# Four layers on one core: step tables, preparation, expert scatters, turn-back and output buffers changed together

## Chip, cores, metric

The kernel runs on one core of a Trainium2 chip. The metric is the device time of one execution in microseconds (us), the median of the runs shown. TensorE does the matrix products, VectorE (DVE), ScalarE (ACT) and GpSimd (POOL) the rest, SyncE (SP) issues most of the DMAs; DMAs issued by ScalarE and GpSimd stand in queues of their own.

## What is computed

Sixteen sequences of 512 tokens with 128 channels go through four layers. After each one its result is added to its input and layer-normalised:

```
x = layernorm(x + rwkv6_attention(x))   # token shift, low-rank mixes, decayed linear attention, group norm, gate
x = layernorm(x + prototype_moe(x))     # V = x Wv + bv; 8 experts of 32 wide, top 2 of a normed score, dense
x = layernorm(x + min_gru(x))           # z, h~ = x Wz, x Wh; h = scan of (1 - z) h + z g(h~)
x = layernorm(x + capacity_moe(x))      # 8 experts of 512 wide, top 2, at most N*2/8 tokens each, gelu
```

## The kernel before

**Preparation.** SP loads the packed parameters (`par`), the masks and row 0. TensorE makes seven small products of parameters (ending at line 695). VectorE clears buffers and derives constants (lines 1038 to 1082); its helper `setup` lets each instruction raise a semaphore and then waits for it, so that no instruction starts before the one ahead of it is done.

**Row loop.** One sequence is a row. The first three layers and the routing of the fourth are cut into steps of five stages, `mix`, `wkv`, `ffn`, `gru` and `pick`; each engine has a table of (stage, step, lag) written out by hand, and works through it once per turn, doing in turn i the step of row i - lag. `pipeline` writes five turns at the start and four at the end out, and loops over the rest. So several rows are under way at a time, and the order in a table, with the waits on semaphores inside the steps, sets the order of the work on each engine. Names that the prediction uses: `mix 0` and `mix 1` make `dx` and `x_mixed`; `mix 2` to `mix 7` the five mixes, whose sums `mixed` GpSimd finishes in its steps `mix 4` to `mix 8` (line 1340); `mix 16` is the gate's product; `wkv 0` to `wkv 6` are the levels of the attention, each TensorE products (line 757), `att` and `key` on VectorE; `wkv 9` makes `state` and `wkv 10` uses it (line 801); `wkv 13` is the group norm's root, `wkv 18` makes `gn_rows` and turns it on TensorE (line 807); `wkv 20` is the output product (lines 813, 816); `wkv 21` layer norm 1's variance and root (`ln_var`, `ln_rstd`, lines 1174 and 1334). `ffn 1`, `ffn 2` and `ffn 4` make the router's scores, with GpSimd's root `rc` (128x32) in `ffn 2` and a short one in `ffn 5`; `ffn 6` norms them; `ffn 9` to `ffn 11` are the weights' transposes and the expert products; `ffn 12` is layer norm 2's variance and root. `gru 0` to `gru 3` make the scan and `gru_y`, `gru 5` layer norm 3's root, `gru 6` and `gru 7` the logits, `pick 0` finds the best two (`chosen`), `gru 9` counts ranks, `gru 11` the slots, and in `gru 16` GpSimd scatters the row's tokens into `slots_in` by eight indirect DMAs (line 1383). All roots are GpSimd's, all go through line 1334.

**SP in the row loop.** In each turn it loads `x_in` (`mix 0`, waits until the row before is mixed), `x_res` (`wkv 7`) and writes zeros over a sixteenth of `parts` (`mix 2`); in the first two rows also four times 1 MB of empty slots over `slots_in`.

**Experts.** 32 tiles of 512 slots, four per expert. For tile g, TensorE does four groups `up` of three products each (lines 366 to 368), transposes tile g + 1 in (line 330), turns the result of tile g - 2 back (`turn_back`, line 346) and does the twelve products `down` of tile g - 1 (lines 337 to 339). ScalarE does gelu, the rounded copies and `down_t`; VectorE `low`, `take_tile` and `gated_rows`, which writes `tile_out` (line 446); GpSimd scatters `tile_out` into `parts` by four indirect DMAs (line 482). `turns` writes the first and the last pair of experts out and loops over the two between.

**Last stage.** Per row SP loads two parts of each token, GpSimd adds them (line 506) and takes the root of the variance (line 516), VectorE does the statistics (lines 528 to 543), ScalarE scales into `y_out` (line 562; two buffers) and issues the store itself (line 566).

Of the kernel before, what the change touches and what calls it, by code (L numbers as in the profile page):

```python
# [15 lines left out]
ALU = mybir.AluOpType  # L16
# [4 lines left out]
AX_X = mybir.AxisListType.X  # L21

P = 128
T = 512
B = 16
SUB = T // P
HEADS, HS = 2, 64
RANK = 32
# [8 lines left out]
DEEP = 4  # L37
EPS = 1e-5
# [21 lines left out]
def build_network(nc, x_t, params, masks, experts, out):  # L60
    with ExitStack() as ctx:
# [19 lines left out]
        def p(name, lo=0, hi=None, parts=P):  # L81
# [155 lines left out]
            " last_rstd_ready shift_ready y_out_ready out_stored0 out_stored1")  # L237
# [30 lines left out]
        y_out = sb("y_out", [P, 2, SUB, P])  # L268
# [9 lines left out]
        out_stored = (sem["out_stored0"], sem["out_stored1"])  # L278
# [42 lines left out]
        def experts_pe(pe):  # L321
# [36 lines left out]
            def turn(pair, first, final):  # L358
                for u in range(tiles_turn):
# [4 lines left out]
                    for m in range(KT):  # L364
                        past(pe, sem["act_ready"], (g - 1) * KT + m + 1)
# [5 lines left out]
                    if not (first and u <= 1):  # L371
                        turn_back(g - 2, b)
# [47 lines left out]
        def experts_dve(dve):  # L420
# [28 lines left out]
            def turn(pair, first, final):  # L449
                for u in range(tiles_turn):  # L450
                    g, b = pair * tiles_turn + u, u % 2
                    low(g, b, 0)
# [3 lines left out]
                    if not (first and u <= 1):  # L456
                        gated_rows(g - 2, b, (u - 2) % tiles_turn)
# [14 lines left out]
        def experts_pool(pool):  # L472
# [3 lines left out]
            def turn(pair, first, final):  # L476
# [9 lines left out]
            turns(pool, E1 // 2, turn)  # L486
# [68 lines left out]
        def last_act(act):  # L555
            def turn(quad, first, final):
                for n in range(DEEP):
                    row, s = quad * DEEP + n, n % 2
                    act.wait_ge(sem["shift_ready"], row + 1)
                    past(act, out_stored[s], (quad * 2 + n // 2) * 16)  # L560
# [8 lines left out]
            for s in range(2):  # L569
                act.wait_ge(out_stored[s], 16 * (B // 2))  # L570
# [10 lines left out]
            (MIX, 0, 0), (WKV, 7, 1), (MIX, 2, 0),  # L581
        )
        PE_ORDER = (
            (FFN, 9, 4), (MIX, 16, 2), (FFN, 10, 4), (WKV, 1, 2), (WKV, 18, 3), (FFN, 11, 4), (WKV, 2, 2),
            (WKV, 20, 3), (FFN, 12, 4), (MIX, 2, 1), (FFN, 13, 4), (WKV, 3, 2), (GRU, 0, 4), (WKV, 21, 3),
            (WKV, 4, 2), (GRU, 1, 4), (MIX, 3, 1), (FFN, 0, 3), (WKV, 5, 2), (MIX, 4, 1), (FFN, 1, 3),
            (FFN, 3, 3), (WKV, 6, 2), (MIX, 5, 1), (MIX, 6, 1), (GRU, 4, 4), (FFN, 5, 3), (WKV, 7, 2),
            (MIX, 7, 1), (WKV, 8, 2), (WKV, 9, 2), (MIX, 8, 1), (WKV, 10, 2), (GRU, 6, 4), (MIX, 9, 1),
            (MIX, 11, 1), (MIX, 13, 1), (WKV, 0, 1), (GRU, 9, 4),
# [432 lines left out]
        def _(dve):  # L1022
# [32 lines left out]
            for n in range(4):  # L1055
                rows = slice(n * RANK, (n + 1) * RANK)
                setup(v.tensor_copy(lora_bz[rows, n, :], p("lora_b")[rows]))
# [426 lines left out]
```

## Time and profile before

| | |
|---|---|
| median of three runs | 1116.61 us (1114.16 to 1117.16) |
| profiled execution | 1124.32 us, its span 1122.5 us |
| TensorE busy | 902.4 us, 80% of the span |
| VectorE busy | 797.9 us, 71% |
| GpSimd busy | 609.5 us, 54% |
| ScalarE busy | 562.0 us, 50% |
| granted TensorE clock, mean | 0.899 |

Shares of busy time are means over stages that differ; the rows further down are read stage by stage. Times in them are counted from the first instruction. In square brackets stands how long the engine was idle ahead of an instruction and what ended that.

### The profile page before, as it was taken

To read this page: it belongs to the slowest core of one execution; us is meant where nothing else is said; L and a number is where in the kernel's file an instruction comes from. 1 tells how busy PE (TensorE), PEld (TensorE's weight loads), DVE (VectorE), ACT (ScalarE), POOL (GpSimd) and SP (SyncE) were. 2 spreads that over 40 slices of the span, in tenths; PEclk is the share of its full clock that TensorE was granted. 3 is DMA by queue.
4 is the path that set the end of the run, shared out by engine and by line. 5 is a ranking of instruction groups with operands and counts; after the bars stand their busy time and mean duration, and the time that the engine had idled before them with its cause. 6 is when DMAs were issued, how large, how long until landed. Compare 5 with 4: busy or idle time off the path is not lost. (4 is left out here: it accounts for less than half of the span.)

```text
span 1122.5 us, 23331 instructions
## 1 busy us (share of the span) xinstructions
PE 902.4 (80%) x7952; PEld 598.9 (53%) x7952; DVE 797.9 (71%) x2141; ACT 562.0 (50%) x1436; POOL 609.5 (54%) x500
## 2 busy tenths in 40 slices
PE   3678899989899999898899998774529999999400
PEld 1345555655555556565556565543317888888300
DVE  4347788798888888878988887634126777777275
ACT  0234454454463554545545545523218888888235
POOL 0124157476575584565755845634422666666685
PEclk8899999899999999899999998956559999999855
DMA  9961101101101011011011010100011233332185
GB/s 201 173 76 32 36 11 49 47 19 47 40 26 47 17 39 54 12 47 44 21 47 37 26 50 1 64 9 3 9 36 53 87 99 98 103 107 69 42 287 162
DMA packets 48466, 68.20 MB, mean 61 GB/s; under 512 B 6390, under 2 KB 31296, under 8 KB 48288
## 3 DMA queue, kind: packets, MB, share of 16 engines
q1 hardware_dynamic: 31776, 48.40, 17.6%
q0 software_dynamic: 8192, 14.97, 4.1%
q10 hardware_dynamic: 8448, 4.20, 1.2%
q8 instruction: 27, 0.44, 0.2%
q14 instruction: 23, 0.19, 0.1%
HBM read 31.49 MB, written 38.01 MB: 62 GB/s over the span
## 5 line engine op out<-in xcount | busy, mean ns | idle before, releaser
L482 POOL DMA_INDIRECT parts<-tile_out,tile_dest x128 | 137.3, 1073 | 95.6 <-issue 64.7
L1383 POOL DMA_INDIRECT slots_in<-x_rows,slot_scatter x128 | 139.5, 1090 | 50.2 <-issue 50.2
L1334 POOL TENSOR_TENSOR ln_rstd<-ln_var,powers 128x4 f32<-128x4 f32 x48 | 47.7, 1004 | 192.5 <-DVE ln_var L1233 180.8
L1340 POOL TENSOR_TENSOR mixed<-mixed,x_in 128x512 f32<-128x512 f32 x80 | 93.9, 1190 | 67.2 <-DVE mixed L1096 67.0
L436 DVE TENSOR_TENSOR act_low<-act_h,act_high 128x512 fp32r<-128x512 f32 x128 | 85.4, 688 | 54.3 <-ACT act_high L386 54.3
L1136 DVE COPY_PREDICATED att<-mask,wkv_banks 128x512 f32<-128x512 uint32 x112 | 81.0, 723 | 27.8 <-PE wkv_banks L757 27.1
L1334 POOL TENSOR_TENSOR rc<-rc_sq,powers 128x32 f32<-128x32 f32 x16 | 87.3, 5458 | 22.9 <-DVE rc_sq L1190 22.9
L757 PEld LDWEIGHTS wkv_banks<-recep,key 64*64 64x64 f32 x3072 | 56.9, 139 | 71.4 <-issue 69.7
L757 PE MATMUL wkv_banks<-recep,key 64*64 64x64 f32 x3072 | 69.1, 229 | 20.9 <-DVE key L1126 15.5
L386 ACT CAST act_high<-act_h 128x512 fp32r<-128x512 f32 x128 | 76.0, 623 | 0.0
L715 PE MATMUL mix<-lora,lora_bz 128*128 128x512 f32 x128 | 67.1, 628 | 1.2 <-ACT lora L898 1.2
L1096 DVE SCALAR_TENSOR_TENSOR mixed<-mix,par,dx 128x512 f32<-128x512 f32 x80 | 59.6, 747 | 10.9 <-PE mix L715 10.7
L1334 POOL TENSOR_TENSOR gn_rstd<-gn_var,powers 128x8 f32<-128x8 f32 x16 | 26.7, 1669 | 58.0 <-DVE gn_var L1163 58.0
L405 ACT ACTIVATE act_h<-wkv_banks,expert_par 128x512 f32<-128x512 f32 x64 | 43.1, 689 | 28.0 <-PE wkv_banks L368 28.0
L337 PE MATMUL tail<-act_high,w_high 128*128 128x512 f32 x128 | 53.0, 414 | 0.0
L339 PE MATMUL tail<-act_high,w_low 128*128 128x512 f32 x128 | 50.4, 393 | 0.0
L338 PE MATMUL tail<-act_low,w_high 128*128 128x512 f32 x128 | 49.9, 390 | 0.0
L898 ACT ACTIVATE tanh_z<-gru,small 128x512 f32<-128x512 f32 x16 | 11.0, 687 | 75.4 <-PE gru L868 75.4
L562 ACT ACTIVATE y_out<-y_rows,shift,last_rstd 128x128 f32<-128x128 f32 x64 | 26.3, 482 | 41.6 <-DVE shift L543 27.9
L405 ACT ACTIVATE act_h<-ffn,expert_par 128x512 f32<-128x512 f32 x64 | 44.6, 698 | 0.0
L898 ACT ACTIVATE att_off<-wkv_banks 64x512 f32<-64x512 f32 x16 | 9.5, 592 | 63.0 <-PE wkv_banks L767 63.0
L1126 DVE TENSOR_TENSOR key<-key,total 128x256 f32<-128x256 f32 x96 | 40.3, 420 | 0.0
(270 smaller groups left out, 2562.9 us busy)
## 6 DMA issues: line engine op xcount, KB each, us to landing
slots_in<-empty_slot SPq DMA_DIRECT2D x8, 1040.0 KB, 22.6
tile_in<-slots_in SPq DMA_DIRECT2D x32, 260.0 KB, 2.7
parts<-no_output SPq DMA_DIRECT2D x16, 512.0 KB, 3.6
part_in<-parts SPq DMA_DIRECT2D x16, 512.0 KB, 4.5
expert_par<-experts SPq DMA_DIRECT2D x8, 514.5 KB, 4.4
x_in<-x_t SPq DMA_DIRECT2D x16, 256.0 KB, 2.7
x_res<-x_t SPq DMA_DIRECT2D x16, 256.0 KB, 2.8
out_dram<-y_out ACTq DMA_DIRECT2D x16, 256.0 KB, 2.9
```

The costliest lines, as they stand in the source:

```text
L337: mm(down_bank[:, :], w2_of(w_high, s, k), act_high[:, b, k, :], start=(k == 0), stop=False)
L386: nc.scalar.copy(act_high[:, b, m, :], act_h[:, b, m, :]).then_inc(sem["act_high_ready"], 1)
L405: nc.scalar.activation(act_h[:, b, m, :], up_banks[m][:, :], ACT.Gelu, bias=b1_of(s, m)).then_inc(sem["act_ready"], 1)
L436: v.tensor_tensor(act_low[:, b, m, :], act_h[:, b, m, :], act_high[:, b, m, :], ALU.subtract).then_inc(sem["act_split_ready"], 1)
L482: nc.gpsimd.indirect_dma_start(parts, bass.IndirectOffsetOnAxis(ap=tile_dest[:, u, r:r + 1], axis=0), tile_out[:, b, r, :], None, bounds_c ...
L715: mm(ps[:, :], lhs, rhs, start=True, stop=True).then_inc(sem["miu_ps"], 1)
L757: last = mm(by_head[q * 64:q * 64 + 64, h, c, :], key[h * 64:h * 64 + 64, tok], right[h * 64:h * 64 + 64, tok], start=True, stop=True)
L1096: stt(mixed[:, f, :], (mix0, mix1)[f % 2][:, :], p("lam", f, f + 1), dx[:, :], ALU.add, ALU.mult).then_inc(sem["mixed_part"], 1)
L1136: v.copy_predicated(att[:, :, :, :], mask[:, step, :].unsqueeze(1).unsqueeze(1).to_broadcast([P, HEADS, SUB, 64]), by_head).then_inc(sem[" ...
L1334: return g.tensor_tensor(out, in_, powers[:, which, 0:n], ALU.pow)
L1340: g.tensor_tensor(mixed[:, f, :], mixed[:, f, :], x_in[:, 1:T + 1], ALU.add).then_inc(sem["mixed_ready"], 1)
L1383: g.indirect_dma_start(slots_in, bass.IndirectOffsetOnAxis(ap=slot_scatter[:, n * SUB + c:n * SUB + c + 1], axis=0), x3_rows[:, n, c, :], ...
```

## The change

Five things are edited together.

1. **Tables.** The five tables are replaced. Their steps are the same; each table starts at another step, most lags are one lower, SP's are higher for `x_res` and the zero fill, and some steps change places.
2. **Preparation.** Most VectorE instructions there raise their semaphore without a wait behind them (`free`); explicit waits stand ahead of the few that read an earlier result, and of the last one. Memsets stand ahead of the wait for the parameters, instructions that read TensorE's products at the end.
3. **Expert scatters.** GpSimd's turns are one loop over four pairs, with no turn written out.
4. **Turn-back.** TensorE turns tile g - 2 back ahead of the third `up` group instead of behind the transposes, and VectorE does `gated_rows` at the head of a tile.
5. **Output.** `y_out` has four buffers instead of two, and four semaphores.

```diff
                     for m in range(KT):
+                        if m == 2 and not (first and u <= 1):
+                            turn_back(g - 2, b)
                         past(pe, sem["act_ready"], (g - 1) * KT + m + 1)
...
                         transpose_tile(g + 1, 1 - b)
-                    if not (first and u <= 1):
-                        turn_back(g - 2, b)
...
+                    if not (first and u <= 1):
+                        gated_rows(g - 2, b, (u - 2) % tiles_turn)
                     low(g, b, 0)
                     low(g, b, 1)
                     if not (final and u == tiles_turn - 1):
                         take_tile(g + 1, 1 - b, (u + 1) % tiles_turn)
-                    if not (first and u <= 1):
-                        gated_rows(g - 2, b, (u - 2) % tiles_turn)
...
-            turns(pool, E1 // 2, turn)
+            with pool.Fori(0, E1 // 2) as pair:
+                turn(pair)
...
-                    row, s = quad * DEEP + n, n % 2
+                    row, s = quad * DEEP + n, n % OUTS
                     act.wait_ge(sem["shift_ready"], row + 1)
-                    past(act, out_stored[s], (quad * 2 + n // 2) * 16)
+                    past(act, out_stored[s], quad * (DEEP // OUTS) * 16)
...
         SP_ORDER = (
-            (MIX, 0, 0), (WKV, 7, 1), (MIX, 2, 0),
+            (WKV, 7, 3), (MIX, 0, 1), (MIX, 2, 3),
         )
         PE_ORDER = (
-            (FFN, 9, 4), (MIX, 16, 2), (FFN, 10, 4), (WKV, 1, 2), (WKV, 18, 3), (FFN, 11, 4), (WKV, 2, 2),
-            (WKV, 20, 3), (FFN, 12, 4), (MIX, 2, 1), (FFN, 13, 4), (WKV, 3, 2), (GRU, 0, 4), (WKV, 21, 3),
-            (WKV, 4, 2), (GRU, 1, 4), (MIX, 3, 1), (FFN, 0, 3), (WKV, 5, 2), (MIX, 4, 1), (FFN, 1, 3),
-            (FFN, 3, 3), (WKV, 6, 2), (MIX, 5, 1), (MIX, 6, 1), (GRU, 4, 4), (FFN, 5, 3), (WKV, 7, 2),
-            (MIX, 7, 1), (WKV, 8, 2), (WKV, 9, 2), (MIX, 8, 1), (WKV, 10, 2), (GRU, 6, 4), (MIX, 9, 1),
-            (MIX, 11, 1), (MIX, 13, 1), (WKV, 0, 1), (GRU, 9, 4),
+            (WKV, 20, 2), (FFN, 11, 3), (WKV, 2, 1), (FFN, 12, 3), (MIX, 2, 0), (FFN, 13, 3), (WKV, 3, 1),
+            (MIX, 3, 0), (WKV, 21, 2), (GRU, 0, 3), (WKV, 4, 1), (FFN, 0, 2), (GRU, 1, 3), (WKV, 5, 1),
+            (FFN, 1, 2), (MIX, 4, 0), (MIX, 5, 0), (WKV, 6, 1), (MIX, 6, 0), (FFN, 3, 2), (WKV, 7, 1),
+            (MIX, 7, 0), (FFN, 5, 2), (GRU, 4, 3), (WKV, 8, 1), (WKV, 9, 1), (MIX, 8, 0), (GRU, 6, 3),
+            (WKV, 10, 1), (MIX, 9, 0), (MIX, 11, 0), (MIX, 13, 0), (GRU, 9, 3), (WKV, 0, 0), (FFN, 9, 2),
+            (WKV, 18, 1), (MIX, 16, 0), (FFN, 10, 2), (WKV, 1, 0),
         )
...
         DVE_ORDER = (
-            (WKV, 2, 2), (FFN, 12, 4), (WKV, 21, 3), (FFN, 13, 4), (WKV, 3, 2), (WKV, 4, 2), (MIX, 3, 1),
-            (GRU, 1, 4), (GRU, 2, 4), (WKV, 5, 2), (FFN, 1, 3), (MIX, 4, 1), (GRU, 3, 4), (FFN, 2, 3),
-            (WKV, 6, 2), (MIX, 5, 1), (WKV, 7, 2), (MIX, 6, 1), (GRU, 5, 4), (MIX, 7, 1), (FFN, 4, 3),
-            (WKV, 9, 2), (FFN, 6, 3), (GRU, 7, 4), (PICK, 0, 4), (WKV, 13, 2), (FFN, 8, 3), (MIX, 0, 0),
-            (WKV, 18, 2), (WKV, 0, 1), (FFN, 10, 3), (FFN, 11, 3), (WKV, 1, 1), (GRU, 11, 4), (GRU, 12, 4),
-            (WKV, 19, 2), (MIX, 1, 0), (MIX, 20, 1),
+            (FFN, 6, 3), (PICK, 0, 4), (WKV, 13, 2), (FFN, 8, 3), (WKV, 18, 2), (GRU, 11, 4), (WKV, 0, 1),
+            (FFN, 10, 3), (WKV, 19, 2), (FFN, 11, 3), (GRU, 12, 4), (MIX, 0, 0), (WKV, 1, 1), (MIX, 1, 0),
+            (WKV, 21, 2), (FFN, 12, 3), (WKV, 2, 1), (MIX, 20, 1), (FFN, 13, 3), (WKV, 3, 1), (MIX, 3, 0),
+            (WKV, 4, 1), (WKV, 5, 1), (FFN, 1, 2), (GRU, 1, 3), (MIX, 4, 0), (FFN, 2, 2), (MIX, 5, 0),
+            (WKV, 6, 1), (GRU, 2, 3), (GRU, 3, 3), (WKV, 7, 1), (MIX, 6, 0), (MIX, 7, 0), (GRU, 5, 3),
+            (FFN, 4, 2), (WKV, 9, 1), (GRU, 7, 3),
         )
         POOL_ORDER = (
-            (GRU, 5, 4), (FFN, 5, 3), (MIX, 5, 1), (GRU, 10, 4), (MIX, 6, 1), (MIX, 7, 1), (MIX, 8, 1),
-            (WKV, 13, 2), (FFN, 12, 3), (WKV, 21, 2), (GRU, 16, 4), (MIX, 4, 0), (FFN, 2, 2),
+            (WKV, 21, 2), (FFN, 12, 3), (GRU, 16, 4), (MIX, 4, 0), (MIX, 5, 0), (FFN, 2, 2), (MIX, 6, 0),
+            (GRU, 5, 3), (FFN, 5, 2), (MIX, 7, 0), (GRU, 10, 3), (WKV, 13, 1), (MIX, 8, 0),
         )
...
+            def free(ins):
+                steps[0] += 1
+                ins.then_inc(sem["setup_dve"], 1)
+
...
-            setup(v.memset(att[:, :, :, :], 0.0))
+            free(v.memset(att[:, :, :, :], 0.0))
...
             dve.wait_ge(sem["masks_in"], 16)
+            dve.wait_ge(sem["setup_dve"], steps[0])
             v.memset(small[:, 9:10], 0.0).then_inc(sem["setup_done"], 1)
```

ScalarE's table changes in the same way: `wkv 19` and `ffn 9` stand ahead of `mix 14`, `wkv 20` ahead of `ffn 11`, `mix 2` and `wkv 21` ahead of `gru 0`, `ffn 0` ahead of `gru 1`.

## Rows read from the trace of the kernel before

**Rows 1.** Busy time by stage: stretch, length, PE, PEld, DVE, ACT, POOL, clock, DMA, GB/s.

```profile
835.80:1052.50 216.70, 209.36 (x1024) 171.26 (x1024) 152.95 (x294) 173.92 (x295) 128.04 (x119) 0.99 0.29 84
...
1065.80:1122.50 56.70, 0.00 (x0) 0.00 (x0) 37.09 (x176) 26.35 (x64) 39.41 (x32) 0.50 0.71 222
```

**Rows 2.** The same view for two periods of the row loop.

```profile
391.40:435.30 43.90, 41.26 (x433) 25.57 (x434) 37.61 (x101) 22.18 (x68) 27.14 (x21) 0.96 0.12 36
435.30:482.00 46.70, 42.91 (x434) 26.33 (x434) 37.80 (x101) 22.35 (x69) 27.13 (x21) 0.93 0.11 34
```

**Rows 3.** Timeline of the start: start and length in us, engine, line, operation.

```profile
9.09 0.17 DVE L1046 COPY dest<-par 128x8 f32<-128x8 f32 x1 [5.02 <-DMA par<-params]
...
12.34 0.36 PE L695 MATMUL mix<-par 128*128 128x1 f32 x2
...
17.74 0.69 DVE L1087 TENSOR_TENSOR dx<-x_in 128x512 f32<-128x512 f32 x1
...
36.15 0.69 PE L757 MATMUL wkv_banks<-recep_u,key 64*64 64x64 f32 x32
...
41.57 0.69 DVE L1087 TENSOR_TENSOR dx<-x_in 128x512 f32<-128x512 f32 x1 [11.64 <-DMA x_in<-x_t]
```

**Rows 4.** Timeline of SP's DMA issues at the start.

```profile
3.07 22.93 SPq L649 DMA_DIRECT2D slots_in<-empty_slot  x4
31.45 1.73 SPq L641 DMA_DIRECT2D x_in<-x_t  x1
...
86.46 0.33 SPq L654 DMA_DIRECT2D x_res<-x_t  x1
```

**Rows 5.** Timeline of TensorE while the zero fill runs.

```profile
69.39 0.74 PE L789 MATMUL tail<-value,att_off 128*64 128x64 f32 x10 [3.56 <-issue]
```

**Rows 6.** Timeline of GpSimd in one period of the row loop.

```profile
391.78 1.98 POOL L1334 TENSOR_TENSOR ln_rstd<-ln_var,powers 128x4 f32<-128x4 f32 x2 [9.90 <-DVE ln_var L1233]
...
404.85 1.11 POOL L1340 TENSOR_TENSOR mixed<-mixed,x_in 128x512 f32<-128x512 f32 x1
407.14 5.46 POOL L1334 TENSOR_TENSOR rc<-rc_sq,powers 128x32 f32<-128x32 f32 x1 [1.18 <-DVE rc_sq L1190]
...
424.19 1.65 POOL L1334 TENSOR_TENSOR gn_rstd<-gn_var,powers 128x8 f32<-128x8 f32 x1 [3.01 <-DVE gn_var L1163]
```

**Rows 7.** Timeline of VectorE in the same period and into the next.

```profile
404.66 1.86 DVE L1253 SCALAR_TENSOR_TENSOR gru_y<-hidden,x 128x512 f32<-128x512 f32 x1
...
412.64 0.22 DVE L1194 TENSOR_REDUCE rc_sum<-rc 128x8 f32<-128x64 f32 x1 [0.76 <-POOL rc L1334]
...
416.12 0.98 DVE L1205 TENSOR_TENSOR rc_norm<-rc_cen,rc_rstd 128x64 f32<-128x64 f32 x1
...
423.71 0.22 DVE L1319 TENSOR_TENSOR chosen<-hot 128x64 f32<-128x64 f32 x1
...
435.49 0.16 DVE L1233 TENSOR_SCALAR ln_var<-ffn 128x4 f32<-128x4 f32 x1 [0.36 <-PE ffn L674]
```

**Rows 8.** Timeline of GpSimd, VectorE and TensorE at the end of the experts.

```profile
1045.00 1.16 POOL L482 DMA_INDIRECT parts<-tile_out,tile_dest  x1 [2.08 <-issue]
...
1045.23 0.68 DVE L446 TENSOR_TENSOR tile_out<-gru,tile_gate 128x512 f32<-128x512 f32 x1
...
1047.60 0.66 PE L346 MATMUL gru<-par,down_t 128*128 128x128 f32 x4 [0.78 <-ACT down_t L391]
...
1063.58 0.97 POOL L482 DMA_INDIRECT parts<-tile_out,tile_dest  x1 [0.30 <-issue]
```

**Rows 9.** ScalarE in the last stage: its waits (us, times, longest), its last row.

```profile
ACT y_out L562 <- DMA out_dram<-y_out: 13.7, 11, 3.0
...
1118.08 1.65 ACT L562 ACTIVATE y_out<-y_rows,shift,last_rstd 128x128 f32<-128x128 f32 x4 [0.51 <-DMA out_dram<-y_out]
```

**Rows 10.** Timeline of GpSimd in the last stage: the root of two rows.

```profile
1084.03 1.02 POOL L516 TENSOR_TENSOR last_rstd<-last_var,powers 128x4 f32<-128x4 f32 x1 [0.29 <-DVE last_var L539]
...
1086.49 1.02 POOL L516 TENSOR_TENSOR last_rstd<-last_var,powers 128x4 f32<-128x4 f32 x1 [0.20 <-DVE last_var L539]
```

## What the change should do to the time

> **What bounds the kernel now.** I read the busy time by stage first, then the same view for single periods of the row loop, then the instructions of each engine in one period with the idle time ahead of them, and last the end of each stage. There are four stages: a short preparation, the row loop to about 836 us, the experts, where TensorE is busy 209 of 217 us, and the last layer norm, where TensorE is idle and GpSimd (39 of 57), VectorE (37) and ScalarE (26) share the work [rows 1].
>
> In the row loop a busy TensorE (41.3 of 43.9 us) is not quite the bound. The row whose period is 43.9 holds a stretch at half clock, and the next one, with twice as much of it later in the row, takes 46.7 [rows 2]. So part of TensorE's work has slack and another part has none. What has none is a ring through three engines. GpSimd takes the roots of layer norms 2 and 1 (1.98), issues eight scatters, adds one `mixed`, stands 1.18 for VectorE, and takes the long root `rc` (5.46) [rows 6]. VectorE stands 0.76 for that root, then works almost without a break to `chosen` at 423.93; TensorE goes from there through FFN steps 9 to 12, until `ln_var` at 435.49 starts GpSimd's next round [rows 7]. A shorter row must shorten this ring.
>
> **The change part by part**, against the profiled execution: 1124.3 us, its span 1122.5 and 1.8 around it. That is 0.7% over the median of 1116.6, so a sum in it is scaled by 0.993.
>
> **Preparation and first rows.** VectorE's work on the parameters runs from 9.09 to 17.74, where `dx` of row 0 starts [rows 3]: 34 instructions, nearly all waiting for the one before. Four memsets now come before the parameters land, and what needs no product runs unchained; I estimate 3 us for it, so TensorE's last setup product, done at 12.70 [rows 3], decides. Behind it stand six instructions and a wait, 1.7 as I add them up. `dx` then starts at 14.4: **-3.3**. Bounds: 0, if the waits cost nothing, and -5.0, if nothing stood behind the products.
>
> The new SP order also moves the zero fill two rows later, so that `x_in` of row 1 no longer stands behind 4 MB of it. In the trace that load is issued at 31.45, and VectorE stands 11.64 us until 41.57 [rows 3, 4]. Issued 3.3 earlier it has 5.4 us to land before TensorE's first level (end 36.84, now 33.5 [rows 3]) wants VectorE anyway; the first `att`, which followed that `dx` at 42.2, then runs at 33.6. That is 8.6 with the 3.3 inside, so **-8.6** for both. The eight zero-fill DMAs are moved past `x_in` and `x_res` on SP. Each burst of four holds SP's queue for 22.9 us [rows 4] and would now run from about 58 to 81, ahead of `x_res` of row 1. That load is issued at 86.46 in the trace [rows 4], so it would go 3 us later than it could, and TensorE takes it some 36 us on; the second burst stands the same way ahead of `x_res` of row 2, and the first scatter into the zeroed slots comes some 25 us after it. So the cover holds for data. It is thin for TensorE's program: in the old flood TensorE once stood 3.56 for no semaphore [rows 5]. That stall may go and others may come under the new floods: 0, bounds -3.6 and +7.
>
> **Tables.** With the rotation taken out, the order is nearly the old one; these moves touch the ring. (a) `wkv 20` is ahead of `ffn 11`, so layer norm 1's root is off GpSimd before layer norm 2's is due: half of the 1.98 leaves the ring. (b) GpSimd adds `mixed` 1 ahead of `rc`, and VectorE does `ffn 2` ahead of the scan and `gru_y`: a sum of 1.11 takes the place of the 1.18 wait. GpSimd's arc: **-1.05**. (c) GpSimd's sums meet VectorE's chain (`rc_norm` takes 0.98 [rows 7], and I count 2.6 us of such excess in four instructions); two of them move away, but the logits now wait for a later root of layer norm 3: **-0.6**. (d) TensorE does `wkv 18` ahead of `mix 16` and `ffn 10`, and it wants `gn_rows`, which follows a GpSimd root of 1.65 [rows 6] that starts only after `chosen`. I get 0.7 of standing there, 0.2 for `ffn_sq`, and 0.3 for `wkv 0`, now between `gru 9` and `ffn 9`: **+1.2**. Behind TensorE's wait stand `mix 16` and FFN 10 to 12. The sum is -0.45 a row; I take **-0.4** over 13 rows, **-5**. The bounds are all of TensorE's idle time, 43.9 less 41.3, and the longest row against the usual one: -2.6 and +2.8 a row [rows 2].
>
> One rule bears on (c). In the trace VectorE's `gru_y` starts at 404.66, ahead of a GpSimd sum at 404.85, and lasts 1.86, where a VectorE instruction of that size can take 0.69 [rows 3, 6, 7]. The Trainium skill ("SBUF — State Buffer", "Who interferes with whom") says that a VectorE instruction with two SBUF inputs and a GpSimd one that reads SBUF exclude each other, and that the one issued later blocks. Here the earlier one was the longer. By that rule the sums that stay beside VectorE's chain would cost it nothing wherever it starts first, which is the third rival.
>
> **Experts.** TensorE's instructions are the same. The turn-back moves some 3 us ahead, behind the second group; it needs `down_t`, which ScalarE writes within 1 us of the tile's start, and the two groups before it take 1.4, so nothing waits. VectorE now waits for it at the head of a tile; behind it stands `low 0`, whose input comes later still. In mid-stage this is nothing, bounds -0.3 and +0.3 a tile. At the end it matters: GpSimd, in the code of its peeled last turn, stands 2.08 inside tile 28 and then issues without a pause to 1063.58 [rows 8], while TensorE ends near 1052.5. With the turn-back ahead and no peeled code tile 28 goes out from about 1037, and tile 29 from 1043.4, its `tile_out` being 2.6 ahead of 1045.23; tile 30 waits for TensorE's turn-back (1047.60) and goes from 1049.1, tile 31 follows it, and the last scatter stands at 1058.0 [rows 8]: **-5.5**. Bounds: -2.1, the pause alone, and -6.
>
> **Last stage.** ScalarE waits 11 times for stores, 13.7 us in all, and writes the last row at 1118.08 [rows 9]. Without these waits GpSimd's two instructions per row set the pace, 2.46 [rows 10]. From row 4's root at 1084.03 eleven such steps give row 15's root at 1111.1 and its `y_out` at 1113.1: **-5.0**. Late next is GpSimd. The DMA engines are 0.71 busy over this stage [rows 1], so they can carry the pace. Bounds: 0, if the stores merely land later, and -5.5.
>
> **Sum:** -8.6 - 5 - 5.5 - 5 = -24.1; 1124.3 becomes 1100.2, scaled **1093 us**.
>
> **The rivals.** *The wait at `wkv 18` grows (slower).* GpSimd's root for it was never late, since GpSimd stood 3.01 ahead of it [rows 6]; behind the reordered sums and roots it may start late, and then TensorE stands with the ring behind it. The other parts are worth 19 us, so from 1.5 us a row nothing is left; at 2 a row the time is 1123, at 3 a row 1137. For it: the step is now directly behind `ffn 9`. Against: GpSimd is busy 27 of 43.9 us [rows 2]. *The flood lands on a full pipeline:* two stalls of 3.5 us give 1100. For it [rows 5]; against: one stall was seen in two floods. *The ring gets 1.5 a row shorter,* the excess in (c) gone: 1078. For it: the 0.98 [rows 7] stands in the ring; against: a sum still meets the `ffn 4` chain. *Four output buffers do nothing,* since the DMA engines and not the buffers hold the stores: 1098. For it: stores and part loads share the engines; against: no wait for a store was over 3.0 [rows 9], and two more buffers give each two more rows, 4.9 us.
>
> **How the numbers follow.** Forecast 0.43 (its own range 1086 to 1100); buffers without effect 0.12; flood 0.15; shorter ring 0.15; tables that just eat the gain (1.5 a row) 0.06; slower 0.09. About 0.3% (3.4 us) is what a measurement here can tell from no change. Faster is all but the last two, 0.85; same 0.06; slower 0.09. The range from 1078 to 1112 leaves out the slower case, most of the one that eats the gain, and the far end of the ring's bounds.
>
> **What would show it.** `dx` of row 0 near 14.4 and of row 1 near 34, with no wait of 11.64; rows at 43.5 us; TensorE standing 0.5 to 1 a row ahead of `wkv 18` (line 807); the last scatter some 6 us after TensorE's end instead of 11; ScalarE waiting for no store in the last stage. A row over 45 us, an `x_in` or `x_res` late behind the zero fill, or stores that still hold ScalarE would make it wrong.

## The result, and the profile after

The changed kernel takes **1097.88 us** (median; 1096.21 to 1104.51), the kernel before 1116.61: a ratio of 0.985, with a 95% interval from 0.980 to 0.989. A second measurement of the same kernel, `after_again` below, gave 1099.05 us and 0.981 (0.974 to 0.988). The forecast was 1093. The profiled execution shown here took 1104.51 us, its span 1102.7, beside 1124.3 and 1122.5 of before: 19.8 us less between two executions that both lie some 7 us above the median of their kernel. One of four executions of `both_first` (below), the one that was profiled, ran in a slower state of the chip; it is left out of that kernel's figures, and the table of landmarks has no row for it.

Busy time by stage of the changed kernel: the experts and the last stage, which answer to [rows 1], two periods of the row loop, which answer to [rows 2], and one short stretch inside the first of them.

```profile
823.60:1040.30 216.70, 209.25 (x1024) 169.64 (x1022) 154.75 (x294) 174.84 (x295) 125.38 (x122) 0.99 0.29 84
1049.90:1102.70 52.80, 0.00 (x0) 0.00 (x0) 37.13 (x176) 26.35 (x64) 39.39 (x32) 0.50 0.74 239
385.70:430.40 44.70, 41.19 (x433) 25.84 (x433) 35.83 (x101) 22.35 (x67) 26.55 (x21) 0.96 0.12 35
474.80:518.20 43.40, 39.86 (x434) 25.05 (x434) 35.84 (x101) 22.35 (x67) 26.54 (x21) 1.00 0.11 36
402.40:405.80 3.40, 3.40 (x19) 1.80 (x17) 3.33 (x7) 0.59 (x1) 3.40 (x2) 0.50 0.00 0
```

Two things are to be seen. The experts' length is what it was (216.7), and the last stage is 4 us shorter with the same work in it, at 239 GB/s instead of 222. A row without half clock takes 43.4 us, as forecast, but most rows hold one stretch at half clock (the last line) and take 44.7: of the twelve periods between rows 1 and 13 nine are 44.5 or longer and three 43.1 to 43.4. In before such a stretch cost next to nothing (43.9 [rows 2] beside 43.8 without one); it lay elsewhere in the row, some 26 us behind `ln_var` of layer norm 2, where it now lies some 17 behind.

The start, in the timeline of the changed kernel (answers to [rows 3 to 5]):

```profile
12.11 0.28 DVE L1085 TENSOR_SCALAR c_b_high<-mix 24x128 fp32r<-24x128 f32 x1 [0.88 <-PE mix L697]
...
13.72 0.69 DVE L1100 TENSOR_TENSOR dx<-x_in 128x512 f32<-128x512 f32 x1
...
35.23 0.67 DVE L1100 TENSOR_TENSOR dx<-x_in 128x512 f32<-128x512 f32 x1
...
66.45 16.54 SPq L651 DMA_DIRECT2D slots_in<-empty_slot  x4
83.03 6.18 SPq L656 DMA_DIRECT2D x_res<-x_t  x1
83.79 0.70 PE L759 MATMUL wkv_banks<-recep,key 64*64 64x64 f32 x14 [3.02 <-issue]
```

`dx` of row 0 starts 4.0 us earlier than in before, 1.6 behind VectorE's wait for TensorE's products, and that of row 1 6.3 earlier, with no wait for `x_in`. The zero fill now runs from 66.45, and inside it TensorE stands 3.02 us in the middle of a group of products, for no semaphore. The pause of 3.56 that before had in its zero fill [rows 5] is gone.

The end of the experts and the last stage, from the timeline (answers to [rows 8 to 10]):

```profile
1029.20 1.19 POOL L483 DMA_INDIRECT parts<-tile_out,tile_dest  x1 [2.29 <-issue]
...
1039.87 0.66 PE L347 MATMUL gru<-par,down_t 128*128 128x128 f32 x4 [0.78 <-ACT down_t L392]
...
1047.74 0.97 POOL L483 DMA_INDIRECT parts<-tile_out,tile_dest  x1 [0.30 <-issue]
...
1098.26 1.65 ACT L564 ACTIVATE y_out<-y_rows,shift,last_rstd 128x128 f32<-128x128 f32 x4 [0.51 <-ACT y_out L564]
```

The last scatter follows 7.2 us behind TensorE's end instead of 11, and GpSimd's pause inside tile 28 is still there. ScalarE waits for no store.

Where the time went, by landmarks read from the timelines of the kernels that follow: start of VectorE's `ln_var` of layer norm 2 for four rows, end of TensorE's work, end of the last `y_out` (us).

| kernel | row 0 | row 1 | row 13 | row 15 | TensorE's end | last `y_out` |
|---|---|---|---|---|---|---|
| before | 125.6 | 170.6 | 704.4 | 791.6 | 1052.5 | 1119.7 |
| after | 121.5 | 163.2 | 695.5 | 779.2 | 1040.5 | 1099.9 |
| after_again | 114.6 | 156.3 | 687.5 | 770.6 | 1032.3 | 1091.8 |
| only_prep | 119.2 | 162.7 | 694.8 | 783.7 | 1044.3 | 1112.8 |
| only_tables | 122.3 | 164.0 | 697.2 | 780.5 | 1041.5 | 1110.1 |
| only_turn | 118.5 | 163.5 | 696.2 | 782.0 | 1043.6 | 1107.6 |
| only_loop | 118.5 | 162.0 | 694.1 | 782.7 | 1043.5 | 1110.9 |
| only_outs | 119.3 | 165.6 | 697.6 | 785.0 | 1045.7 | 1109.4 |
| root_first | 109.8 | 151.3 | 662.5 | 747.4 | 1009.3 | 1068.6 |
| route_first | 117.7 | 161.4 | 711.4 | 799.7 | 1060.6 | 1120.1 |
| root_alone | 114.0 | 156.3 | 678.6 | 763.6 | 1025.0 | 1085.5 |
| root_old_sp | 121.5 | 163.0 | 674.8 | 758.5 | 1019.8 | 1080.4 |
| root_old_prep | 112.7 | 154.2 | 666.9 | 750.0 | 1011.7 | 1072.2 |

From before to after the 19.8 us come so: 7.4 by row 1, 1.5 over the twelve periods up to row 13, 3.5 in the last two rows, 3.4 more by the last scatter (1063.58 to 1047.74), 4.0 in the last stage. But `only_turn`, `only_loop` and `only_outs` run the same code as before up to the experts, and reach row 0 at 118.5 to 119.3. The profiled execution of before was some 7 us late there, and that of after too, beside `after_again`: the start scatters by nearly as much as was forecast for it. Part of that lateness is the landing of `x_in`: `dx` of row 1 starts at 41.57 in before [rows 3], and at 37.9 to 38.7 in `only_turn`, `only_outs`, `only_loop` and `only_prep`, all with SP's old table. So what the new start is worth by row 1 isn't 7.4 for certain: beside the 162.0 to 165.6 of these four, after has 163.2 and `after_again` 156.3.

### The profile page after: what moved, and what is told of

The parts are those of the page before. It is cut to its first block, busy times and chain, and to the rows that moved or that the text cites. A ratio compares the mean times of both kernels' runs of the same rounds, so it can differ in the third digit from the quotient of the medians.

```text
span 1102.7 us, 23380 instructions
## 1 busy us (share of the span) xinstructions
PE 898.4 (81%) x7952; PEld 598.8 (54%) x7952; DVE 774.2 (70%) x2141; ACT 563.9 (51%) x1436; POOL 594.9 (54%) x500
## 4 chain that ended last, share of the span: by engine, by line
PE 61%; DVE 14%; issue 13%; ACT 6%; POOL 4%; DMA 2%; DVEq 0%; POOLq 0%; ACTq 0%; SPq 0%
PE wkv_banks L759 5%; PE mix L717 5%; PE tail L338 2%; PE tail L340 2%; PE tail L339 2%; ACT wkv_sq L900 2%; DVE mixed L1109 2%; PE tail L815 2%; POOL slots_in L1396 2%; PE wkv_banks L369 2%; PE ffn L840 1%; PE mix L730 1%; PE ffn L676 1%; PE tail L791 1%; PE mix L734 1%
## 5 line engine op out<-in xcount | busy, mean ns | idle before, releaser
L483 POOL DMA_INDIRECT parts<-tile_out,tile_dest x128 | 132.0, 1031 | 97.6 <-DVE tile_out L447 65.7
L1396 POOL DMA_INDIRECT slots_in<-x_rows,slot_scatter x128 | 137.2, 1072 | 50.2 <-issue 50.2
L1353 POOL TENSOR_TENSOR mixed<-mixed,x_in 128x512 f32<-128x512 f32 x80 | 86.7, 1095 | 70.8 <-DVE mixed L1109 70.8
L1149 DVE COPY_PREDICATED att<-mask,wkv_banks 128x512 f32<-128x512 uint32 x112 | 81.2, 725 | 49.1 <-PE wkv_banks L759 45.6
L717 PE MATMUL mix<-lora,lora_bz 128*128 128x512 f32 x128 | 70.6, 658 | 1.4 <-ACT lora L900 1.4
L1109 DVE SCALAR_TENSOR_TENSOR mixed<-mix,par,dx 128x512 f32<-128x512 f32 x80 | 58.2, 743 | 11.1 <-PE mix L717 10.8
L406 ACT ACTIVATE act_h<-wkv_banks,expert_par 128x512 f32<-128x512 f32 x64 | 43.1, 688 | 28.1 <-PE wkv_banks L371 27.8
L900 ACT ACTIVATE tanh_h<-ffn,small 128x512 f32<-128x512 f32 x32 | 22.4, 700 | 46.5 <-PE ffn L840 46.5
L900 ACT ACTIVATE gru_sq<-gru 128x128 f32<-128x128 f32 x64 | 16.8, 277 | 54.5 <-PE gru L878 54.5
L406 ACT ACTIVATE act_h<-ffn,expert_par 128x512 f32<-128x512 f32 x64 | 44.5, 695 | 0.0
L447 DVE TENSOR_TENSOR tile_out<-gru,tile_gate 128x512 f32<-128x512 f32 x32 | 22.1, 689 | 31.8 <-PE gru L347 31.8
```

The costliest lines, as they stand in the source:

```text
L406: nc.scalar.activation(act_h[:, b, m, :], up_banks[m][:, :], ACT.Gelu, bias=b1_of(s, m)).then_inc(sem["act_ready"], 1)
L483: nc.gpsimd.indirect_dma_start(parts, bass.IndirectOffsetOnAxis(ap=tile_dest[:, u, r:r + 1], axis=0), tile_out[:, b, r, :], None, bounds_c ...
L717: mm(ps[:, :], lhs, rhs, start=True, stop=True).then_inc(sem["miu_ps"], 1)
L1109: stt(mixed[:, f, :], (mix0, mix1)[f % 2][:, :], p("lam", f, f + 1), dx[:, :], ALU.add, ALU.mult).then_inc(sem["mixed_part"], 1)
L1149: v.copy_predicated(att[:, :, :, :], mask[:, step, :].unsqueeze(1).unsqueeze(1).to_broadcast([P, HEADS, SUB, 64]), by_head).then_inc(sem[" ...
L1353: g.tensor_tensor(mixed[:, f, :], mixed[:, f, :], x_in[:, 1:T + 1], ALU.add).then_inc(sem["mixed_ready"], 1)
```

## The experiments

**One part alone.** Each of these is the kernel before with one part of the change.

`only_prep`: VectorE's preparation.

```diff
+            def free(ins):
+                steps[0] += 1
+                ins.then_inc(sem["setup_dve"], 1)
...
-            setup(v.memset(att[:, :, :, :], 0.0))
+            free(v.memset(att[:, :, :, :], 0.0))
```

> The kernel before with VectorE's new preparation alone (old tables, old end of the experts, two output buffers). Forecast: dx of row 0 starts at 14.4 instead of 17.74, and the 3.3 us reach the end: about 1113.3 us against 1116.6. Rival: row 0 starts 3.3 to 4 us earlier, but x_in of row 1 still lands at 41.5 behind the 4 MB zero fill, so that VectorE's wait for it grows from 11.6 to about 15 us and nothing reaches the end: 1116.6.

Measured: 1118.17 us, ratio 1.0016 (0.9992 to 1.0040). In its timeline, the starts of `dx` of rows 0 and 1:

```profile
14.56 0.69 DVE L1098 TENSOR_TENSOR dx<-x_in 128x512 f32<-128x512 f32 x1
...
38.70 0.69 DVE L1098 TENSOR_TENSOR dx<-x_in 128x512 f32<-128x512 f32 x1 [10.25 <-DMA x_in<-x_t]
```

The rival holds: 14.56 is the forecast 14.4, and row 1 starts where it does without the new preparation (38.5 in `only_loop`), behind `x_in`. Alone this part gives nothing.

`only_tables`: the four engine tables, without SP's.

```diff
         POOL_ORDER = (
-            (GRU, 5, 4), (FFN, 5, 3), (MIX, 5, 1), (GRU, 10, 4), (MIX, 6, 1), (MIX, 7, 1), (MIX, 8, 1),
...
+            (WKV, 21, 2), (FFN, 12, 3), (GRU, 16, 4), (MIX, 4, 0), (MIX, 5, 0), (FFN, 2, 2), (MIX, 6, 0),
```

> The kernel before with the new tables of TensorE, ScalarE, VectorE and GpSimd alone; SP's table, the preparation and the stages behind the row loop stay as before. Forecast: 0.4 us a row over 13 rows, spread evenly, -5 us: 1111.5. Rival, read from the trace of after: rows inside the loop gain nothing on balance (43.4 us without a stretch at half clock, 44.7 with one), and what is gained lies in the last three rows, behind the loop: layer norm 2 of row 12 within 2 us of before, the first expert tile about 7 us earlier, 1109.5. Second rival: those 7 us come from the new start and not from the tables: 1116.6.

Measured: 1108.39 us, ratio 0.9917 (0.9892 to 0.9941), 9.3 us. Between rows 1 and 13 it takes 533.2 us; the kernels with the old tables take 532.0 to 533.8. So the loop itself gives nothing. From row 0 to row 1 it takes 41.7 (old tables: 43.5 to 46.3), and in the last two rows 83.3 (old: 85.8 to 88.9), which is the first rival for the loop and the last rows; that the filling gains too it didn't say. The gain lies where the pipeline fills and drains. Some 6 us come from there by the profile; the rest of the 9.3 doesn't show in this one execution, the longest of its ten.

`only_turn` and `only_loop`: the two halves of the edit to the experts.

```diff
                     for m in range(KT):
+                        if m == 2 and not (first and u <= 1):
+                            turn_back(g - 2, b)
...
-            turns(pool, E1 // 2, turn)
+            with pool.Fori(0, E1 // 2) as pair:
+                turn(pair)
```

> The kernel before with the turn-back ahead of the third group and VectorE's rows at the head of a tile, and nothing else. From TensorE's last turn-back to the last scatter there are 11.5 us before. Forecast: without the loop GpSimd's pause of 2.08 inside tile 28 stays, and the turn-back is worth the rest, 5.5 - 2.1 = 3.4: 8.1 us, 1113.2. Rival: the pause is not tied to the turn-back, and the part is worth all that after gained there, 3.7 to 4: 7.6 us, 1112.8. Other rival: scatters are paced by GpSimd alone, so nothing is gained: 11.5 us, 1116.6.

> The kernel before with GpSimd's expert scatters as one loop, without peeled first and last turns, and nothing else. Forecast: the pause of 2.08 us inside tile 28 belongs to the peeled code and goes with it, and the end comes 2.1 us earlier: 1114.5. Rival: the pause is there in a loop as well (after shows 2.29 at 1026.9 inside tile 28), so the end gains nothing: 1116.6.

Measured: `only_turn` 1113.91, 0.9995 (0.9967 to 1.0024); `only_loop` 1118.11, 1.0010 (0.9982 to 1.0037). The ends of the experts, first `only_turn`, then `only_loop`, GpSimd's pause and last scatter and TensorE's last turn-back in their timelines:

```profile
1032.32 1.19 POOL L482 DMA_INDIRECT parts<-tile_out,tile_dest  x1 [2.29 <-issue]
...
1042.99 0.66 PE L346 MATMUL gru<-par,down_t 128*128 128x128 f32 x4 [0.78 <-ACT down_t L391]
...
1050.86 0.97 POOL L482 DMA_INDIRECT parts<-tile_out,tile_dest  x1 [0.30 <-issue]
```

```profile
1036.03 1.16 POOL L482 DMA_INDIRECT parts<-tile_out,tile_dest  x1 [2.08 <-issue]
...
1042.83 0.66 PE L346 MATMUL gru<-par,down_t 128*128 128x128 f32 x4 [0.78 <-ACT down_t L391]
...
1054.61 0.97 POOL L482 DMA_INDIRECT parts<-tile_out,tile_dest  x1 [0.30 <-issue]
```

The turn-back gives 3.9 us at the end (7.9 behind TensorE's last turn-back, 11.8 in `only_loop`), and takes some 0.9 back on the way there (row 15 to TensorE's end 261.7 against 260.7). The 3.0 us that are left are just within its interval; the timing alone, 0.6 us, doesn't tell them from nothing. The loop gives nothing: the pause of 2.08 is there in it as well. It is 2.29 in the kernels that move the turn-back, peeled or not. What makes it wasn't settled.

`only_outs`: four output buffers.

```diff
+OUTS = 4
...
-        y_out = sb("y_out", [P, 2, SUB, P])
+        y_out = sb("y_out", [P, OUTS, SUB, P])
```

> The kernel before with four output buffers and nothing else. Forecast: ScalarE waits for no store, and from the first y_out to the last 43.9 us become 38.9: -5.0, 1112. From the trace of after: -3.9, 1113. Rival: the DMA engines hold the stores and not the buffers: 0, 1117.

Measured: 1113.60, ratio 0.9964 (0.9937 to 0.9991), 4.0 us. From the first `y_out` to the last it takes 40.3 us instead of 43.9. ScalarE's waits in its stage, all of them for VectorE or itself, beside 13.7 for stores in [rows 9]:

```profile
ACT y_out L563 <- DVE shift L544: 37.5, 15, 24.1
...
ACT y_out L563 <- ACT y_out L563: 0.5, 1, 0.5
```

Added up, the five parts alone give 11 us (9.3 + 4.0 + 0.6 - 1.1 - 1.8), the whole change 17 to 21. The 6 to 10 that are missing are hardly more than the uncertainty of such a sum (some 7 us, an estimate from the five intervals). None of the five had SP's new table, which wasn't run alone; whether the preparation is worth more beside it is tried further down.

**Why a row with half clock is long.** In the changed kernel, from the timeline of the period 385.7 to 430.4 (GpSimd, VectorE and TensorE together):

```profile
397.90 2.17 POOL L1353 TENSOR_TENSOR mixed<-mixed,x_in 128x512 f32<-128x512 f32 x2
...
398.07 2.04 DVE L1203 TENSOR_SCALAR rc_sq<-norm_sq 128x32 f32<-128x32 f32 x1
...
400.20 5.46 POOL L1347 TENSOR_TENSOR rc<-rc_sq,powers 128x32 f32<-128x32 f32 x1
...
402.22 0.99 PE L769 MATMUL wkv_banks<-recep,key 64*64 64x64 f32 x16 [2.30 <-DVE key L1139]
...
404.01 0.69 DVE L1266 SCALAR_TENSOR_TENSOR gru_y<-hidden,x 128x512 f32<-128x512 f32 x1
...
408.54 0.17 DVE L1269 TENSOR_SCALAR ln_var<-ln_ms 128x4 f32<-128x4 f32 x1 [1.77 <-ACT gru_sq L900]
408.62 0.21 DVE L1207 TENSOR_REDUCE rc_sum<-rc 128x8 f32<-128x64 f32 x1
...
408.79 1.02 POOL L1347 TENSOR_TENSOR ln_rstd<-ln_var,powers 128x4 f32<-128x4 f32 x1 [2.07 <-DVE ln_var L1269]
```

GpSimd's first two sums now stand back to back, and VectorE's `rc_sq`, which starts 0.17 behind them, ends 0.04 behind them: it takes 2.04 us, in before 0.18. Everything behind it on VectorE is late, level 6 among it, so TensorE stands 2.30 us at 399.9. The clock falls at 402.4, right behind that, and the products that follow (FFN 5, GRU 4) go to ScalarE's `gru_sq` and VectorE's `ln_var`. VectorE takes that ahead of `rc_sum`, though the root `rc` has been ready since 405.66. So the ring no longer closes through the root but through TensorE. In a row without a stretch `ln_var` waits 0.42 for `gru_sq` instead of 1.77:

```profile
496.52 0.17 DVE L1269 TENSOR_SCALAR ln_var<-ln_ms 128x4 f32<-128x4 f32 x1 [0.42 <-ACT gru_sq L900]
```

The stretch makes it 1.35 later, and the row is 1.3 longer: TensorE's idle time is 3.5 us in rows of either kind (44.70 less 41.19, 43.40 less 39.86), so nothing gives way. In before it was 3.85 in a row without a stretch (43.77 less 39.92) and 2.6 in one with it [rows 2], and that was the slack. What brings the clock down isn't shown by this: `rc_sq` takes 2.03 or 2.04 and TensorE waits 2.2 to 2.3 in all twelve rows, the three without a stretch among them.

The trials of that, beside the changed kernel once more:

> The changed kernel once more, beside the three that follow, for a ratio with more runs and a second profile. Two readings of the gain of 1.5 %: the parts tried alone so far (preparation 1.0016, tables 0.9917, turn-back 0.9995, loop 1.0010) and four output buffers at 3.9 us give about 0.99 together, 1105 us; or they help each other, and the ratio stays at 0.985, 1100 us.

`root_first` and `route_first`:

```diff
-            (WKV, 21, 2), (FFN, 12, 3), (GRU, 16, 4), (MIX, 4, 0), (MIX, 5, 0), (FFN, 2, 2), (MIX, 6, 0),
+            (WKV, 21, 2), (FFN, 12, 3), (GRU, 16, 4), (MIX, 4, 0), (FFN, 2, 2), (MIX, 5, 0), (MIX, 6, 0),
```

```diff
-            (WKV, 6, 1), (GRU, 2, 3), (GRU, 3, 3), (WKV, 7, 1), (MIX, 6, 0), (MIX, 7, 0), (GRU, 5, 3),
-            (FFN, 4, 2), (WKV, 9, 1), (GRU, 7, 3),
+            (WKV, 6, 1), (GRU, 2, 3), (GRU, 3, 3), (WKV, 7, 1), (MIX, 6, 0), (MIX, 7, 0), (FFN, 4, 2),
+            (GRU, 5, 3), (WKV, 9, 1), (GRU, 7, 3),
...
-            (GRU, 5, 3), (FFN, 5, 2), (MIX, 7, 0), (GRU, 10, 3), (WKV, 13, 1), (MIX, 8, 0),
+            (FFN, 5, 2), (GRU, 5, 3), (MIX, 7, 0), (GRU, 10, 3), (WKV, 13, 1), (MIX, 8, 0),
```

> The changed kernel with GpSimd's long root (FFN step 2) ahead of its second sum (MIX step 5), as in the order before. If the two sums back to back are what makes VectorE's rc_sq take 2.04 us and holds the root: the root starts 1 us earlier, TensorE's wait of 2.30 us ahead of level 6 (WKV 7) falls to about 1.3, rows with a stretch at half clock go from 44.7 to about 43.9, and nine such rows give -7 us against the changed kernel. Rival: in those rows VectorE starts on the root's result only after ln_var, 3 us after the root is ready, so that an earlier root changes nothing: 0.

> The changed kernel with the chain of FFN step 4 ahead of GRU step 5 on VectorE, and the root of FFN 5 ahead of that of GRU 5 on GpSimd. If rows with a stretch at half clock are long because the ring's FFN 4 stands behind ln_var (408.54, with the root ready at 405.66): it starts 2.9 us earlier there and nothing changes in rows without, so nine rows go from 44.7 to 43.4: -12 us against the changed kernel. Rival: the ring closes elsewhere (TensorE, busy 41 us a row, or the logits, which want the later root of layer norm 3): 0, or +0.5 a row, +6.

> Both of the two edits of order together. If each shortens the ring in rows with half clock and the two add up as far as a row without half clock (43.4): -12 us against the changed kernel, no more than the second alone. If the ring itself is shortened in all rows, -1 a row more: -24. Rival: 0.

Measured: after_again 1099.05, 0.981 (0.974 to 0.988), near its second reading; **root_first 1073.78, 0.960 (0.954 to 0.966)**; route_first 1127.13, 1.008 (1.004 to 1.011); both_first 1128.12 to 1143.36 in three executions, 1.016 (1.007 to 1.024). The same stretch in `root_first`, its timeline and one of its periods by busy time:

```profile
419.18 1.11 POOL L1353 TENSOR_TENSOR mixed<-mixed,x_in 128x512 f32<-128x512 f32 x1
...
419.34 1.00 DVE L1203 TENSOR_SCALAR rc_sq<-norm_sq 128x32 f32<-128x32 f32 x1
...
420.42 5.46 POOL L1347 TENSOR_TENSOR rc<-rc_sq,powers 128x32 f32<-128x32 f32 x1
...
422.44 0.68 PE L769 MATMUL wkv_banks<-recep,key 64*64 64x64 f32 x16 [1.25 <-DVE key L1139]
...
427.42 0.61 DVE L1269 TENSOR_SCALAR ln_var<-ln_ms 128x4 f32<-128x4 f32 x1 [0.42 <-ACT gru_sq L900]
427.94 0.21 DVE L1207 TENSOR_REDUCE rc_sum<-rc 128x8 f32<-128x64 f32 x1
```

```profile
407.00:449.60 42.60, 40.09 (x433) 24.98 (x433) 35.28 (x102) 22.50 (x67) 26.53 (x21) 1.00 0.10 37
```

One sum beside `rc_sq` instead of two: 1.00 instead of 2.04, and TensorE's wait 1.25 instead of 2.30. What was expected of that came, and more: 25 us instead of 7. Rows without half clock fell as well, from 43.4 to 42.6 us, TensorE's idle time in them from 3.5 to 2.5, and between rows 1 and 13 not one row holds a stretch at half clock any more: 511.2 us for the twelve periods, where after takes 532.3. The reading behind `route_first`, that a row with half clock is long because FFN 4 stands behind `ln_var`, did not hold. In that kernel:

```profile
411.71 0.21 DVE L1207 TENSOR_REDUCE rc_sum<-rc 128x8 f32<-128x64 f32 x1
...
412.98 2.06 POOL L1347 TENSOR_TENSOR rc_rstd<-rc_sum,powers 128x8 f32<-128x8 f32 x1 [1.23 <-DVE rc_sum L1213]
415.01 1.00 POOL L1347 TENSOR_TENSOR ln_rstd<-ln_var,powers 128x4 f32<-128x4 f32 x1
...
418.49 0.19 DVE L1273 TENSOR_TENSOR logits<-gru,ln_rstd 128x32 f32<-128x32 f32 x1 [1.00 <-PE gru L676]
```

`rc_sum` is early, but layer norm 3's root now stands behind the longer root `rc_rstd`, and the logits wait for it, by way of ScalarE's `x_rows` and TensorE's product: the rival that was named, and at 45.7 us a row dearer than it was priced. `both_first` is slower than before too, against both of its readings; why wasn't settled.

**Does the sum beside `rc_sq` do it, and does more of it help?** `root_alone` has the root ahead of both sums.

```diff
-            (WKV, 21, 2), (FFN, 12, 3), (GRU, 16, 4), (MIX, 4, 0), (MIX, 5, 0), (FFN, 2, 2), (MIX, 6, 0),
-            (GRU, 5, 3), (FFN, 5, 2), (MIX, 7, 0), (GRU, 10, 3), (WKV, 13, 1), (MIX, 8, 0),
+            (WKV, 21, 2), (FFN, 12, 3), (GRU, 16, 4), (FFN, 2, 2), (MIX, 4, 0), (MIX, 5, 0), (GRU, 5, 3),
+            (FFN, 5, 2), (MIX, 6, 0), (MIX, 7, 0), (GRU, 10, 3), (WKV, 13, 1), (MIX, 8, 0),
```

> The changed kernel with GpSimd's long root (FFN step 2) ahead of both sums (MIX steps 4 and 5), which follow it, and the sum of MIX step 6 behind the roots of GRU 5 and FFN 5. With two sums ahead of the root rc_sq takes 2.04 us, with one 1.00; if the sums are the cause it takes about 0.2 with none, TensorE's wait ahead of level 6 falls from 1.25 to about 0.4, and a row goes from 42.6 to 41.8: -10 us against 1073.8, 1064. Rival: the ring closes elsewhere at 42.6 (the sums behind the root now hold layer norm 3's root, or TensorE waits for exp_w): rc_sq is short, but the time stays at 1074, or grows by up to 0.5 a row, 1080.

Measured: 1087.75, 0.970 (0.966 to 0.974). Its timeline, in a row without half clock:

```profile
563.05 0.18 DVE L1203 TENSOR_SCALAR rc_sq<-norm_sq 128x32 f32<-128x32 f32 x1
...
563.32 5.46 POOL L1347 TENSOR_TENSOR rc<-rc_sq,powers 128x32 f32<-128x32 f32 x1 [0.45 <-DVE rc_sq L1203]
...
565.36 0.68 PE L769 MATMUL wkv_banks<-recep,key 64*64 64x64 f32 x16 [0.46 <-DVE key L1139]
...
574.11 2.14 POOL L1353 TENSOR_TENSOR mixed<-mixed,x_in 128x512 f32<-128x512 f32 x2
...
575.19 1.14 DVE L1218 TENSOR_TENSOR rc_norm<-rc_cen,rc_rstd 128x64 f32<-128x64 f32 x1
...
580.75 0.41 PE L887 MATMUL gru<-chosen,par 128*128 128x32 f32 x2 [0.70 <-DVE chosen L1332]
```

That the sums hold `rc_sq`, and `rc_sq` TensorE, is shown: with two sums, one and none beside it `rc_sq` takes 2.04, 1.00 and 0.18, and TensorE waits 2.30, 1.25 and 0.46. The gain isn't there: the row stays at 42.6, as the rival said, for the two sums that were put off now stand beside `rc_norm` (1.14; 0.23 in after), and TensorE, which in `root_first` and after never waited for `chosen`, waits 0.70 for it. And half clock is back, in six of the twelve periods (43.9 to 45.5), which puts the time beyond the rival's 1080. So the length of the wait at level 6 doesn't by itself decide whether the clock falls; what does wasn't settled.

**The preparation and SP's table, on `root_first`,** where no half clock blurs the loop.

```diff
-            (WKV, 7, 3), (MIX, 0, 1), (MIX, 2, 3),
+            (MIX, 0, 0), (WKV, 7, 1), (MIX, 2, 0),
```

> The changed kernel with the long root ahead of one sum (1073.8), and with SP's table of before. Forecast: x_in of row 1 stands behind the zero fill again, dx of row 1 starts at about 38.5 instead of 33.4, and the 5.3 us reach the end: 1079. Rival: the wait is covered, since the first rows are held by something else: 1074. Second rival: it is better, since the floods then fall on a nearly empty pipeline and not on TensorE's levels at 70 to 125 us: 1070.

> The changed kernel with the long root ahead of one sum (1073.8), and with the preparation of before. Alone, on the kernel before, the new preparation gave nothing (1.0016), although dx of row 0 started 3.2 us earlier: x_in of row 1 still came with the zero fill. If that was the cause, then with SP's new table the 3.3 us do reach the end, and the old preparation costs them: 1077. Rival: the first row has slack of its own: 1074.

Measured: with SP's old table 1079.92, 0.964 (0.962 to 0.967); with the old preparation 1082.70, 0.970 (0.966 to 0.974). Against `root_first` in a timing of its own both differences, 5 and 11 us, carry an uncertainty of 7 to 8, so the first isn't told from zero. The starts of `dx` are sharper: that of row 1 in `root_first`, the same in `root_old_sp`, and those of rows 0 and 1 in `root_old_prep`:

```profile
33.42 0.68 DVE L1100 TENSOR_TENSOR dx<-x_in 128x512 f32<-128x512 f32 x1
```

```profile
38.80 0.69 DVE L1100 TENSOR_TENSOR dx<-x_in 128x512 f32<-128x512 f32 x1 [4.04 <-DMA x_in<-x_t]
```

```profile
16.27 0.69 DVE L1089 TENSOR_TENSOR dx<-x_in 128x512 f32<-128x512 f32 x1
...
36.16 0.68 DVE L1089 TENSOR_TENSOR dx<-x_in 128x512 f32<-128x512 f32 x1
```

With SP's old table row 1 waits for `x_in` again and starts 5.4 later, the forecast 5.3. With the old preparation row 0 starts 3.0 later (13.22 in `root_first`) and row 1 2.7, and neither waits: once `x_in` is out of the flood's way, the 3 us pass on to row 1. SP's table pays without the new preparation too, though: 36.16 stands against the 37.9 to 38.5 of `only_turn`, `only_outs` and `only_loop`, where both are old and VectorE waits 7.1 to 8.7 for `x_in`. How much reaches the end is less certain. At row 15 `root_old_sp` is 11.1 behind and `root_old_prep` 2.6, in one profile each; row 0 alone is 11.7 late in the first, more than the 5.4 and a pause of 2.48 of TensorE in the early flood make up, and the same code scatters by 7 there.

## Why the forecast came out as it did, step by step

**Preparation and first rows, -8.6.** The mechanism was right, and so were its landmarks (14.4 forecast, 13.7 measured; 34 and 35.2). The runs add what the sum had left implicit: the preparation pays nothing alone, as long as row 1 waits for `x_in`. Its size in this pair of profiles was 7.4 by row 1; but the 41.57 that the 8.6 was read from belongs to a late execution, and beside the usual 37.9 to 38.7 `dx` of row 1 gains only 3 to 6 us. **The flood, taken at 0,** came out so in this pair: a pause of 3.02 came where one of 3.56 went. One of the two floods has it, 3.02 in after and 2.47 to 2.75 in `after_again`, `route_first` and `root_alone`, none in `root_first` and `root_old_prep`; the rival's second stall didn't come.

**Tables, -0.4 a row.** Of a row without half clock the sum and its subtotals came out, two of them by luck. From `ln_var`, in us, each row without half clock (before 482.2 to 526.0, after 475.0 to 518.4, root_first 407.0 to 449.6):

| from `ln_var` of layer norm 2 to | before | after | root_first |
|---|---|---|---|
| first scatter | 2.40 | 1.43 | 1.43 |
| start of root `rc` | 15.60 | 14.51 | 13.47 |
| `rc_sum` | 21.09 | 21.58 | 20.98 |
| `logits` | 27.68 | 25.42 | 24.64 |
| `chosen` | 32.16 | 30.50 | 29.76 |
| next `ln_var` | 43.78 | 43.37 | 42.63 |

(a) and (b), forecast -1.05, are the line of `rc`: -1.09. (c), forecast -0.6: from `rc` to `chosen` 16.56 became 15.99, -0.57. The excess is gone as forecast (`rc_norm` 0.98 to 0.23, `scores` 0.97 to 0.19 and 0.74 to 0.35, 1.9 together), but `rc_sum` starts 1.58 later behind `rc`, so the size is a net of two terms, one of them unforeseen. (d), forecast +1.2: from `chosen` to `ln_var` 11.62 became 12.87, +1.25. And (d) came by another way. TensorE stood 0.03 to 0.17 ahead of `wkv 18`, not 0.7 (so the slower rival had nothing to grow from); `chosen` simply came before TensorE was done with MIX 13 and could use it.

**The step that failed** is the sentence under (b), that a sum takes the place of GpSimd's wait of 1.18 at no further cost. A wait for `rc_sq` can't be filled with an instruction that holds `rc_sq` up: from the end of the last scatter to the root it was 2.31 us before and is 2.29 now. The time of the root was still as forecast, through (a); but the sums held up VectorE's later work, a price that the forecast had put at nothing. From `rc`'s end to `rc_sum` there are 1.6 us, and the ring has left the root and runs through TensorE. There the half clock, which I had counted as slack, costs 1.3 us in nine rows of twelve: 0.4 a row gained without it, 0.8 lost with it, and nothing left over the loop. So the 5 us of the tables aren't there, and that the total came near the forecast is luck in part: a gain that I had not forecast stands in their place, in the filling and the draining of the pipeline (3.5 us in the last two rows, 1.8 or more from row 0 to row 1).

One rule of the Trainium skill bears on that step. The row shows `rc_sq`, a VectorE instruction with one SBUF input of 128x32, starting behind GpSimd's sum and ending with it (2.04, 1.00 and, with no sum beside it, 0.18). The Trainium skill ("SBUF — State Buffer", "Who interferes with whom") says that `tensor_scalar` can enter a mode that takes the ports shared with GpSimd, and that the engine that issues first then has them for its whole instruction while the other is blocked. By that half of the rule, which I didn't apply, the two sums had a price ahead of time. The trace agrees here, where VectorE comes second to a sum. It doesn't for GpSimd's long root: in after `gru_y`, with two SBUF inputs of 128x512, starts at 404.01, 3.8 us into `rc`, and takes 0.69, so not every GpSimd instruction blocks it. The 1.86 of `gru_y` in before [rows 7] still speaks against the rule for VectorE coming first, though less clearly than the prediction had it: GpSimd's last scatter, from 403.73 to 404.84, was under way when it started.

**Experts, -5.5.** The turn-back was right in mechanism and size (3.4 of the 5.5 without the pause; 3.9 measured at the end, less 0.9 on the way). The step that failed here is that the pause of 2.08 belongs to the peeled code: it stands in the loop too, so the last 15 scatters go out one behind the other from 1029.20, and GpSimd, not the tile of TensorE, sets the end. **Last stage, -5.0:** right in mechanism; the size was 3.9 in the profile and 4.0 timed with the buffers alone. The pace was the mis-sized term: from row 4's root to row 15's it took 27.9 us instead of eleven steps of 2.46, 27.1, with three of the roots there at 1.46 to 1.50 instead of 1.02.

## What to carry to other kernels

When an idle gap of one engine is filled with work, ask whether that work slows the very instruction that the gap was waiting for: here a sum of 1.1 us beside VectorE's `rc_sq` cost as much as it filled, and moving one entry of one table back was worth about as much (24 us in the same timing, uncertain by 10) as the whole change (21 there, uncertain by 8). An edit that gives nothing alone, as the preparation here, may only be hidden by the next wait, so try it together with the edit that removes that wait before dropping it. And a row that tolerated half clock did so only because TensorE had idle time to give up: once the order had changed, it was the bound.

## What the runs showed that was not expected

- Some of VectorE's small instructions are held to the end of GpSimd's sum when they start behind it: `rc_sq` 0.18 to 1.00 and 2.04, `rc_norm` 0.23 to 1.14, `ln_var` (128x4) 0.17 to 0.61, each ending 0.03 to 0.08 us after the sum. Others aren't: `logits`, one of whose inputs lies in TensorE's result and not in a buffer, takes 0.19 inside a sum in `root_alone`.
- Stretches at half clock come at most once a row in the changed kernel, within a microsecond of the same place of the row, and whole kernels are free of them: none between rows 1 and 13 in `root_first`, `root_old_sp` and `root_old_prep`, nine in after. Between after and `root_first` a change of order of one 1.1 us sum decided it; why wasn't settled.
- GpSimd stands 2.08 or 2.29 us for no semaphore in tile 28 of the experts, in peeled code and in a loop alike; 2.29 is the figure where the turn-back is moved.
- The same code can differ by 7 us at row 0 from one execution to the next (121.5 and 114.6), while rows inside the loop repeat closely: in these two profiles 43.1 to 43.4 without a stretch at half clock and, but for one row near the start of each (45.0 and 45.6), 44.4 to 44.8 with one.
